# A graph transformer layer: attended values kept in columns and divided there, and the edge layer's messages split in three parts

## The chip, the cores and the metric

The kernel runs on one core of a Trainium2 chip. The metric is the device time of one execution in microseconds (us), as the median of several runs. A core has five engines that run side by side, each through its own queue in order: TensorE (PE, with its weight loads as PEld), VectorE (DVE), ScalarE (ACT), GpSimd (POOL) and SyncE (SP, which only issues transfers here). They wait for each other by semaphores.

## The reference

625 nodes of 512 features go through two mixing layers with random-feature attention and one layer of attention over 10000 edges, each followed by an MLP, and then through a mixture of 16 experts. What the change touches, cut to what matters:

```
# a mixing layer, twice; 8 heads of 64, 256 random features
qp = softmax_kernel(q, proj[i], True)
kp = softmax_kernel(k, proj[i], False)
k_sum = kp.sum(axis=2)
d_inv = 1.0 / jnp.einsum('bhnm,bhm->bhn', qp, k_sum)
ctx = jnp.einsum('bhnm,bhnd->bhmd', kp, v)
o = jnp.einsum('bhmd,bhnm,bhn->bhnd', ctx, qp, d_inv)
x = x + o @ Wo[i] + bo[i]
y = layernorm(x, ln2_g[i], ln2_b[i])
...
# the edge layer
e = jnp.exp(a - mx[dst])
s = jax.ops.segment_sum(e, dst, num_segments=N)
sa = e / s[dst]
msg = v[src] * sa[:, :, None]
agg = jax.ops.segment_sum(msg, dst, num_segments=N).reshape(N, D)
x = agg @ Wo + bo
```

## The kernel before

**Tiling.** The 625 nodes are 5 tiles (T) of 125 (P). "Row form" has nodes on partitions and features along them, 125x512 a tile; "column form" has features on partitions, 4 blocks (KD) of 128, and the 625 nodes along them. A product with a 512x512 weight needs its left side in column form. Each such product is made of three: both factors are split in a high part (rounded to a shorter format by ACT) and a low part (the rest, by a DVE subtraction), and high times high, high times low and low times high are summed. That is the innermost loop of rows_product (L474, matmuls at L480: 12 for one tile of 125 nodes) and of columns_product (L484, L491).

**Banks.** PSUM has 8 banks in two rings of 4. PE fills a bank of ring RV for DVE or of RA for ACT; bank_for waits until the bank's job of four ago is drained, and ready waits for a given job.

**A mixing layer (L = 0 and 1)** makes q, k and v, then the random features, and then walks over the 8 heads, h = 0 to 7 (PE from L648, DVE from L1737, ACT from L1299). For one head PE sums the context (L567, 65 rows: 64 values and, from a column of ones in V1, the sum of the keys' features), DVE copies it out (CTXT, L1739), PE turns it (L574), DVE copies that (CTX, L1743), and attend (L585) multiplies it with the head's turned query features QPT. ACT copies the result, 65 rows in column form, to OCOL (L1303). Later attended_turned (L593) turns it back to row form, and take_o on DVE takes the reciprocal of the 65th value, one per node (REC, L1717, 5 values per partition), and multiplies the 64 others by it into O (L1718), which is the buffer ZB. In between, for the pair of heads to come, PE makes query features (features "qd", L559), DVE finds each row's maximum (q_max, L1683) and the bias (q_bias, L1689), ACT takes the exponential (q_exp, L1283), PE turns the result (queries_turned, L639) and DVE adds a constant (take_queries, L1724). The pair's features come in three groups: after an even head groups 0 and 1, after the following context group 2. DVE also takes the low part of a weight (low_part, L1545) at heads 1, 3 and 5.

After head 7 the 20 blocks of O are turned to column form (transposes "oT", L466), copied out and split by ACT and DVE (from_column_form L1211 to L1218 and L1534, low_columns L1539), and then multiplied with the output weight, five tiles x1 (rows_product, L480). For each tile DVE adds the residual (L1861), takes mean and variance (L1517, L1518), ACT the square root (L1194), DVE its reciprocal (L1522), and normalizes (L1523, into Z). Tiles 0 and 1 are turned for the MLP ("y2") ahead of x1 of tile 3. In layer 0 DVE first splits the edges' exponentials in three (L1851 to L1854) before it takes x1 of tile 0.

**The edge layer (L = 2)** runs over 20 steps j (GP = 20), each a tile of targets and a pair of heads: scores (L684), exponentials, weights, a division of the weights by POOL (L1093), a turn (probs_turned, L696) and gather_messages (L708), whose 128x125 result ACT copies to AGG (L1329, in ZB). Step 4t+3 finishes tile t. After the last step ACT takes the high part of tiles 0 to 3 and then of tile 4 (L1350), DVE the low parts (L1841), and PE makes the five tiles x1.

**Line numbers** are those of the profile. In the changed kernel names stay and lines move.

Of the kernel before, what the change touches and what calls it, by code (L numbers as in the profile page):

```python
# [40 lines left out]
P, T = 125, 5  # L41
# [65 lines left out]
def gps_layer(nc, A, out):  # L107
    ctx = ExitStack()
    with ctx:
# [43 lines left out]
        CTX = sb("CTX", [128, 2, 2, DH + 1])  # L153
# [21 lines left out]
        REC = sb("REC", [P, 2, T])  # L175
# [20 lines left out]
        AGGLOW, AGGHIGH = also("AGGLOW", [128, KD, N], "ZB"), also("AGGHIGH", [128, KD, N], "YT")  # L196
# [5 lines left out]
        OCOL = YTFREE[0:DH + 1, 0:2 * N].rearrange("p (s n) -> p s n", s=2)  # L202
# [11 lines left out]
        O = Z  # L214
# [52 lines left out]

        w_high, w_low, col_high, col_low = sem("w_high"), sem("w_low"), sem("col_high"), sem("col_low")
# [137 lines left out]
        def col_form(tag, L):  # L406

            return 3 * L + (("y1", "y2") if L == GNN else ("y1", "oT", "y2")).index(tag)
# [5 lines left out]
        def z_of(tag, L):  # L414
            return ZG if (tag, L) == ("y2", GNN) else Z
# [19 lines left out]
        def _(pe):  # L435
# [21 lines left out]
            def transposes(tag, L, src, c):  # L457

                t0, t1 = FORMS[c]
                if tag != "oT":  # L460
                    wait(z_ready, z_count(tag, L, t1))
# [12 lines left out]
            def rows_product(job, chunk, t, high=YHIGH, low=YLOW):  # L474

                b = bank_for(RV, job)
                w = chunk % WSLOTS
                for k in range(KD):
# [3 lines left out]
                ins.then_inc(RV.filled, 1)  # L482
# [37 lines left out]
            for L in range(LAYERS):  # L520
# [27 lines left out]
                if L != GNN:  # L548
# [99 lines left out]
                    for h in range(H):  # L648
# [3 lines left out]
                        if h % 2 == 0:  # L652
                            if h:
                                attended_turned(h - 1)
# [7 lines left out]
                        else:  # L662
# [3 lines left out]
                            attended_turned(h - 1)  # L666
# [4 lines left out]
                    attended_turned(H - 1)  # L671
                    ready(RV, ("o", L, H - 1))
# [38 lines left out]

# [1448 lines left out]
```

## Time and profile before

| | us |
|---|---|
| median of 3 runs | 1121.58 |
| lowest and highest | 1120.95, 1121.82 |
| the profiled execution, its own time | 1122.31 |
| span in its trace, first to last instruction | 1120.3 |
| PE busy in the span | 1006.6 (90%) |
| DVE busy | 683.2 (61%) |
| ACT busy | 542.0 (48%) |
| POOL busy | 279.3 (25%) |

Busy time of PE counts matmuls whose ends are modelled, so 90% is not an engine at its peak. The mean granted clock of TensorE is 0.977 of full speed over the span. The chain of waits is followed back from the last instruction, at each step to what released it; idle time of an engine that is not on it costs nothing by itself.

### The profile page before, as it was taken

The numbers are of one execution on the slowest core, as the hardware profiler recorded it, in microseconds if no ns is written. First come the engines' busy times: TensorE is split into PE (matmuls) and PEld (weight loads), VectorE is DVE, ScalarE is ACT, GpSimd is POOL, SyncE is SP. The second block draws the span as 40 slices with busy tenths as digits, with TensorE's granted clock in tenths as the row PEclk, the third lists the DMA queues.
The fourth block names the chain that finished last, engine by engine and source line by source line (L and its number), as shares of the span: only waits on it lengthen the run. The fifth ranks groups of instructions, "written<-read, shape, count | busy, mean of one in ns | idle before, by whom it ended". The sixth has DMA issues, their size and how long they took to land.

```text
span 1120.3 us, 15881 instructions
## 1 busy us (share of the span) xinstructions
PE 1006.6 (90%) x5995; PEld 751.4 (67%) x5995; DVE 683.2 (61%) x1282; ACT 542.0 (48%) x917; POOL 279.3 (25%) x237
## 2 busy tenths in 40 slices
PE   2889879799999999899999988989999898999893
PEld 2866557788878665588889866768888643444341
DVE  7766767767774678573445489958444772444344
ACT  2466534433425664263333479846332223666561
POOL 6102100044433445544441134310000050000004
PEclk9999999899999999999999999989999999999897
DMA  8995401132233121123336546122420786679925
GB/s 248 240 242 185 162 1 38 38 78 49 69 86 96 2 39 3 2 61 81 77 79 154 149 127 160 41 67 76 147 75 1 287 285 200 213 241 371 334 90 166
DMA packets 97627, 141.69 MB, mean 126 GB/s; under 512 B 47524, under 2 KB 47646, under 8 KB 96928
## 3 DMA queue, kind: packets, MB, share of 16 engines
q1 hardware_dynamic: 38942, 84.03, 22.0%
q0 software_dynamic: 49568, 40.52, 16.6%
q10 hardware_dynamic: 9042, 16.13, 4.6%
q8 instruction: 49, 0.80, 0.3%
q14 instruction: 26, 0.21, 0.1%
HBM read 111.58 MB, written 28.88 MB: 125 GB/s over the span
## 4 chain that ended last, share of the span: by engine, by line
PE 67%; DVE 15%; ACT 7%; issue 6%; DMA 2%; POOL 2%; ACTq 1%; SPq 1%; POOLq 0%; DVEq 0%
PE bank L491 20%; PE bank L780 14%; PE bank L480 6%; PE bank L893 5%; PE bank L559 2%; PE bank L907 2%; PE bank L684 2%; PE bank L585 2%; PE bank L696 2%; PE bank L708 2%; PE bank L818 2%; DMA EWS<-in_L_ffn_expert_w_dram 2%; DVE WLOW L1545 1%; PE bank L639 1%; ACT EXPB L1283 1%
## 5 line engine op out<-in xcount | busy, mean ns | idle before, releaser
L1074 POOL DMA_INDIRECT pair_table<-ATTRS,idx x80 | 168.0, 2100 | 303.1 <-DMA pair_table<-ATTRS,idx 201.9
L491 PE MATMUL bank<-YHIGH,WHIGH 128*128 128x314 f32 (+1 forms) x576 | 181.2, 315 | 12.3 <-DVE YLOW L1539 5.3
L491 PE MATMUL bank<-YHIGH,WLOW 128*128 128x314 f32 (+1 forms) x576 | 178.0, 309 | 0.0
L491 PE MATMUL bank<-YLOW,WHIGH 128*128 128x314 f32 (+1 forms) x576 | 178.0, 309 | 0.0
L491 PEld LDWEIGHTS bank<-YHIGH,WHIGH 128*128 128x128 f32 x576 | 110.6, 192 | 16.4 <-issue 11.4
L491 PEld LDWEIGHTS bank<-YLOW,WHIGH 128*128 128x128 f32 x576 | 110.3, 191 | 0.2
L491 PEld LDWEIGHTS bank<-YHIGH,WLOW 128*128 128x128 f32 x576 | 110.2, 191 | 0.0
L1359 ACT ACTIVATE ARENA<-bank,COLS 128x314 f32<-128x314 f32 (+1 forms) x96 | 49.6, 522 | 119.4 <-PE bank L491 119.3
L893 PE MATMUL bank<-EWS,ZB 128*64 x288 | 100.1, 490 | 3.1 <-issue 1.8
L780 PE MATMUL bank<-WHIGH,HTHIGH 128*125 128x512 f32 x240 | 96.2, 401 | 0.0
L780 PE MATMUL bank<-WHIGH,HTLOW 128*125 128x512 f32 x240 | 95.2, 397 | 0.0
L780 PE MATMUL bank<-WLOW,HTHIGH 128*125 128x512 f32 x240 | 95.2, 397 | 0.0
L1545 DVE TENSOR_TENSOR WLOW<-W,WHIGH 128x2048 fp32r<-128x2048 f32 x35 | 81.2, 2321 | 6.0 <-ACT WHIGH L1199 6.0
L1199 ACT CAST WHIGH<-W 128x2048 fp32r<-128x2048 f32 x36 | 68.2, 1909 | 32.3 <-DMA W<-in_L_mix_W_dram 14.8
L893 PEld LDWEIGHTS bank<-EWS,ZB 128*64 128x64 f32 x288 | 38.0, 137 | 56.2 <-issue 56.2
L895 PE MATMUL bank<-EW1B,ZB 128*64 128x384 f32 x216 | 73.0, 488 | 0.0
L1947 DVE TENSOR_TENSOR HTLOW<-ARENA,HTHIGH 128x625 fp32r<-128x625 f32 x48 | 38.3, 806 | 44.0 <-ACT HTHIGH L1383 44.0
L1922 DVE TENSOR_TENSOR MX<-bank,MX 125x512 f32<-125x512 f32 x40 | 27.4, 689 | 51.1 <-PE bank L780 51.1
L907 PE MATMUL bank<-EWS,PROJ 128*64 x108 | 52.0, 619 | 4.2 <-ACT PROJ L1474 4.2
L780 PEld LDWEIGHTS bank<-WHIGH,HTLOW 128*125 128x125 f32 x240 | 44.8, 187 | 11.6
L780 PEld LDWEIGHTS bank<-WHIGH,HTHIGH 128*125 128x125 f32 x240 | 44.9, 187 | 10.8
L780 PEld LDWEIGHTS bank<-WLOW,HTHIGH 128*125 128x125 f32 x240 | 44.9, 187 | 10.7
(345 smaller groups left out, 2136.8 us busy)
## 6 DMA issues: line engine op xcount, KB each, us to landing
EWS<-in_L_ffn_expert_w_dram SPq DMA_DIRECT2D x16, 1536.0 KB, 12.5
W<-in_L_mix_W_dram SPq DMA_DIRECT2D x16, 1024.0 KB, 5.4
EWS<-in_L_ffn_expert_w_dram SPq DMA_DIRECT2D x16, 768.0 KB, 14.7
pair_table<-zero POOLq DMA_DIRECT2D x5, 2441.4 KB, 45.0
ARENA<-pair_table POOLq DMA_DIRECT2D x5, 2187.5 KB, 11.4
W<-in_L_gnn_W_dram SPq DMA_DIRECT2D x8, 1024.0 KB, 5.3
YT<-turn_rows ACTq DMA_DIRECT2D x34, 194.0 KB, 5.4
slot_in<-zero POOLq DMA_DIRECT2D x18, 256.0 KB, 3.8
```

What stands on the lines that cost most here:

```text
L480: ins = pe.matmul(b[0:P, :], X[:, k, t * P:(t + 1) * P], Wp[:, w, k, :], start=(k == 0 and i == 0), stop=(k == KD - 1 and i == 2))
L491: ins = pe.matmul(b[:, 0:n], Wp[:, w, k, m * 128:(m + 1) * 128], X[:, k, n0:n0 + n], start=(k == 0 and i == 0), stop=(k == KD - 1 and i == 2))
L780: ins = pe.matmul(b[0:P, :], X[:, f % 8, t * P:(t + 1) * P], Wp[:, ch % WSLOTS, f % 4, :], start=(f % 4 == 0 and i == 0), stop=(f % 4 == 3 ...
L893: pe.matmul(H_BANK[s][half][0:BLOCK, 0:NI], x_a, EW1[:, bass.ds(slot, 1), k, half * NI:(half + 1) * NI], start=(k == 0), stop=(k == KD - 1))
L895: ins = pe.matmul(H_BANK[s][half][BLOCK:ROWS_TURN, 0:NI], x_b, EW1B[k][:, half * NI:(half + 1) * NI], start=(k == 0), stop=(k == KD - 1))
L907: pe.matmul(O_BANK[0:BLOCK, :], t_a, EW2[:, bass.ds(slot, 1), k, :], start=(k == 0), stop=(k == KI - 1))
L1074: pool.indirect_dma_start(out=pair_table[:, :], out_offset=bass.IndirectOffsetOnAxis(ap=idx[:, j:j + 1], axis=0), in_=VC[:, j, :], in_offs ...
L1199: nc.scalar.copy(WHIGH[:, c % WSLOTS, :, :], weight(c)).then_inc(w_high, 1)
L1359: nc.scalar.activation(HT[:, f % 8, n0 + skip:n0 + n], b[:, skip:n], ACT.Gelu, bias=col("b1", L, f))\
L1545: V.tensor_tensor(WLOW[:, c % WSLOTS, :, :], weight(c), WHIGH[:, c % WSLOTS, :, :].bitcast(F32), ALU.subtract)\
L1922: V.tensor_tensor(dst[:, t, :], b[0:P, :], dst[:, t, :], ALU.add).then_inc(vec_drained, 1)
L1947: V.tensor_tensor(HTLOW[:, f % 8, :], HT[:, f % 8, :], HTHIGH[:, f % 8, :].bitcast(F32), ALU.subtract).then_inc(hid_low, 1)
```

## The change

In the mixing layers the attended values stay in column form. The turned context is copied out in two copies: 64 columns of values, and the column of sums repeated 64 times (CTX, now in a free part of YT). For an even head the values come first, for an odd head the sums, so that attend, now with 128 output rows, has a pair's values on 128 partitions after two heads. ACT copies values to OT and repeated sums to DENP, two copies where one was. ot_part on DVE takes the reciprocal of a pair's 128x625 sums and multiplies OT by it in place; ACT takes the high part (ot_high_part, into HTLOW's place), DVE the low part (ot_low_part, in place). attended_turned, take_o and the "oT" transposes are gone. The last pair's columns come in two parts, 375 and 250 nodes. PE makes the first three of four blocks of x1 for tiles 0 and 1 ahead, and the last block when it is there. The normalized rows go to ZA in the arena.

In the edge layer the high and low parts are made in three pieces, tiles 0 and 1, 2 and 3, and 4, the first two while the last steps still run; PE makes x1 of tiles 0 and 1 at the end of the step loop, in banks of RA, which DVE drains.

```diff
-        OCOL = YTFREE[0:DH + 1, 0:2 * N].rearrange("p (s n) -> p s n", s=2)
+        DENP = YTFREE[:, 0:2 * N].rearrange("p (s n) -> p s n", s=2)
...
+        AGG_PARTS = [(0, 2), (2, 4), (4, T)]
+        OT_PARTS = [(k, 0, N) for k in range(KD - 1)] + [(KD - 1, *columns(c)) for c in range(2)]
...
-                                ins = pe.matmul(b[0:DH + 1, 0:n1 - n0], CTX[:, h % 2, mh, :], QPT[h % 2][:, mh * N + n0:mh * N + n1],
+                                ins = pe.matmul(b[:, 0:n1 - n0], CTX[:, h % 2, mh, :], QPT[h % 2][:, mh * N + n0:mh * N + n1],
...
+                    def early_product(t):
+                        wait(s_drained, 2 * GP)
+                        b = bank_for(RA, ("x1", L, t))
+                        wait(agg_low, agg_part_of(t))
+                        rows_part(b, c0 + 3, t, range(KD), AGGHIGH, AGGLOW).then_inc(act_filled, 1)
...
+                        if j >= GP + 2:
+                            chunk_ready(c0 + 3)
+                            early_product(j - GP - 2)
...
-                    transposes("oT", L, O, 0)
-                    transposes("oT", L, O, 1)
-                    transposes("oT", L, O, 2)
+                    begun = [bank_for(RV, ("x1", L, t)) for t in range(2)]
+                    wait(ot_low, ot_count(L, KD - 1))
+                    for t in range(2):
+                        rows_part(begun[t], c0 + 3, t, range(KD - 1), OHIGH, OLOW)
...
# ACT
-                            nc.scalar.copy(OCOL[:, h % 2, n0:n1], b[0:DH + 1, 0:n1 - n0]).then_inc(act_drained, 1)
+                            at, den_at = DH * (h % 2), DH * (1 - h % 2)
+                            nc.scalar.copy(DENP[at:at + DH, h // 2 % 2, n0:n1], b[den_at:den_at + DH, 0:n1 - n0])
+                            nc.scalar.copy(OT[at:at + DH, h // 2, n0:n1], b[at:at + DH, 0:n1 - n0]).then_inc(act_drained, 1)
...
-                        for at, t0, t1 in ((GP + 1, 0, T - 1), (GP + 2, T - 1, T)):
+                        for at, (t0, t1) in zip((GP - 1, GP, GP + 2), AGG_PARTS):
...
# DVE
-                        then(V.reciprocal(REC[:, h % 2, :], o[:, :, DH]))
-                        V.tensor_tensor(O[:, :, h * DH:(h + 1) * DH], o[:, :, 0:DH],
-                                        REC[:, h % 2, :].unsqueeze(2).to_broadcast([P, T, DH]), ALU.mult).then_inc(vec_drained, 1)
+                    def ot_part(i):
+                        k, n0, n1 = OT_PARTS[i]
+                        wait(act_drained, RA.count(("ocol", L, 2 * k + 1, 0 if n1 < N else 1)))
+                        then(V.reciprocal(DENP[:, k % 2, n0:n1], DENP[:, k % 2, n0:n1]))
+                        V.tensor_tensor(OT[:, k, n0:n1], OT[:, k, n0:n1], DENP[:, k % 2, n0:n1], ALU.mult).then_inc(ot_ready, 1)
...
                         if h % 2 == 0:
-                            if h:
-                                take_o(h - 1)
                             take_context()
                             for i in range(3):
                                 take_queries(h + 1, i)
+                            if h:
+                                ot_part(h // 2 - 1)
+                            if h + 2 == H:
+                                ot_low_part(0)
+                                ot_low_part(1)
...
-                    take_o(H - 1)
+                    ot_low_part(2)
+                    ot_part(3)
+                    ot_part(4)
+                    ot_low_part(3)
+                    ot_low_part(4)
```

Three places in the engines' queues. First DVE at head 2 of a mixing layer, from the copy of the context (YT is CTXT) to the maxima of the next pair. Before:

```order
L1739 COPY YT<-bank 65x256
L1717 RECIPROCAL REC<-bank 125x5
L1718 TENSOR_TENSOR ZB<-bank,REC 125x5x64
L1743 COPY CTX<-bank 128x130
L1724 TENSOR_SCALAR TRB<-bank 128x500 x2
L1724 TENSOR_SCALAR TRB<-bank 128x250
L1683 TENSOR_REDUCE QM<-bank 125x2 x2
```

And after, where the YT of L1774 and L1775 is CTX and that of L1742 is DENP:

```order
L1768 COPY YT<-bank 65x256
L1774 COPY YT<-bank 128x2x64
L1775 COPY YT<-bank 128x2x64
L1753 TENSOR_SCALAR TRB<-bank 128x500 x2
L1753 TENSOR_SCALAR TRB<-bank 128x250
L1742 RECIPROCAL YT<-YT 128x625
L1743 TENSOR_TENSOR ZB<-ZB,YT 128x625
L1708 TENSOR_REDUCE QM<-bank 125x2 x2
```

A reciprocal of 5 values per partition and its product leave their place ahead of the CTX copy, and one of 625 values with its product stands between take_queries and q_max. The same holds at head 4, and at head 6 two ot_low_part follow instead of q_max.

Second DVE from head 7's context to the end of the heads. Before:

```order
L1739 COPY YT<-bank 65x256
L1743 COPY CTX<-bank 128x130
L1717 RECIPROCAL REC<-bank 125x5
L1718 TENSOR_TENSOR ZB<-bank,REC 125x5x64
L1717 RECIPROCAL REC<-bank 125x5
L1718 TENSOR_TENSOR ZB<-bank,REC 125x5x64
L1534 COPY YT<-bank 128x250 x2
L1539 TENSOR_TENSOR YLOW<-YT,YHIGH 128x4x250
```

And after, where HTLOW is OHIGH and AGGLOW is OLOW:

```order
L1768 COPY YT<-bank 65x256
L1774 COPY YT<-bank 128x2x64
L1775 COPY YT<-bank 128x2x64
L1748 TENSOR_TENSOR AGGLOW<-ZB,HTLOW 128x625
L1742 RECIPROCAL YT<-YT 128x375
L1743 TENSOR_TENSOR ZB<-ZB,YT 128x375
L1742 RECIPROCAL YT<-YT 128x250
L1743 TENSOR_TENSOR ZB<-ZB,YT 128x250
L1748 TENSOR_TENSOR AGGLOW<-ZB,HTLOW 128x375
L1748 TENSOR_TENSOR AGGLOW<-ZB,HTLOW 128x250
```

The copies and subtractions of the column form of O are gone, and the last pair's two reciprocals stand ahead of its two low parts.

Third PE at the last two steps of the edge layer. Before:

```order
L708 MATMUL bank<-TRB,V 64x125 x10
L696 MATMUL bank<-ident,YT 125x125 x10
L708 MATMUL bank<-TRB,V 64x125 x10
L480 MATMUL bank<-WHIGH,AGGHIGH 125x512
L480 MATMUL bank<-WLOW,AGGHIGH 125x512
L480 MATMUL bank<-WHIGH,AGGLOW 125x512
```

And after:

```order
L710 MATMUL bank<-TRB,V 64x125 x10
L698 MATMUL bank<-ident,YT 125x125 x10
L491 MATMUL bank<-WHIGH,AGGHIGH 125x512
L491 MATMUL bank<-WLOW,AGGHIGH 125x512
L491 MATMUL bank<-WHIGH,AGGLOW 125x512
...
L710 MATMUL bank<-TRB,V 64x125 x10
L491 MATMUL bank<-WHIGH,AGGHIGH 125x512
```

The 12 matmuls of x1 of tile 0 (three rows of them shown) now stand ahead of the last gather_messages, those of tile 1 behind it.

## Rows read from the trace of the kernel before

**Rows 1.** The page: the chain that ended last, shares by engine.

```profile
PE 67%; DVE 15%; ACT 7%; issue 6%; DMA 2%; POOL 2%; ACTq 1%; SPq 1%; POOLq 0%; DVEq 0%
```

**Rows 2.** Chain of waits, layer 0, heads 0 and 1: start us, us, what.

```profile
98.65 2.11 PE bank L585 x8
...
105.17 0.70 PE bank L559 x4
105.87 0.27 PE bank L574 x2
106.14 0.56 PE bank L593 x5
...
106.72 0.21 DVE REC L1717
...
106.95 0.49 DVE ZB L1718
...
109.29 0.66 PE bank L639 x4
```

**Rows 3.** Timeline of DVE, layer 0: start, us, instruction, [idle before, releaser].

```profile
118.75 1.29 DVE L1683 TENSOR_REDUCE QM<-bank 125x2 f32<-125x512 f32 x2 [2.21 <-PE bank L559]
...
154.41 0.42 DVE L1739 COPY YT<-bank 65x256 f32<-65x256 f32 x1 [3.32 <-PE bank L567]
```

**Rows 4.** DVE groups by form: count, then busy us, mean ns, idle before.

```profile
L1947 DVE TENSOR_TENSOR HTLOW<-ARENA,HTHIGH 128x625 fp32r<-128x625 f32 x48 | 38.3, 806 | 44.0 <-ACT HTHIGH L1383 44.0
...
L1743 DVE COPY CTX<-bank 128x130 f32<-128x130 f32 x16 | 4.6, 290 | 6.2 <-PE bank L574 6.2
...
L1522 DVE RECIPROCAL rstd<-sd 125x1 f32<-125x1 f32 x25 | 4.1, 163 | 9.1 <-ACT sd L1194 9.1
...
L1812 DVE RECIPROCAL rden<-rden 125x2 f32<-125x2 f32 x20 | 3.3, 165 | 0.7
...
L1717 DVE RECIPROCAL REC<-bank 125x5 f32<-125x5 f32 x16 | 3.0, 189 | 7.3 <-PE bank L593 7.3
...
L1571 DVE TENSOR_TENSOR rstd_z<-mv,rstd 125x5 f32<-125x5 f32 x1 | 0.2, 166 | 0.0
```

**Rows 5.** Stretches: bounds, length, busy us (count) by engine, granted clock, DMA.

```profile
162.00:165.00 3.00, 0.31 (x3) 0.08 (x2) 2.18 (x4) 2.02 (x9) 0.00 (x0) 1.00 0.00 0
165.00:168.30 3.30, 3.15 (x8) 2.46 (x9) 2.59 (x6) 2.35 (x4) 0.00 (x0) 0.52 0.00 0
```

**Rows 6.** Timeline of ACT and DVE after head 7, layers 0 and 1.

```profile
157.97 0.36 ACT L1303 COPY YT<-bank 65x250 f32<-65x250 f32 x1 [0.38 <-PE bank L585]
...
167.54 0.49 DVE L1851 CAST EXPB<-ATTRS 125x640 bf16<-125x640 f32 x1
...
169.44 0.83 DVE L1854 TENSOR_TENSOR EXPB<-EXPB 125x640 bf16<-125x640 f32 x1
...
175.03 0.55 DVE L1523 TENSOR_SCALAR ZB<-MX,mv,rstd 125x512 f32<-125x512 f32 x1
...
458.65 0.36 ACT L1303 COPY YT<-bank 65x250 f32<-65x250 f32 x1 [0.38 <-PE bank L585]
...
475.32 0.55 DVE L1523 TENSOR_SCALAR ZB<-MX,mv,rstd 125x512 f32<-125x512 f32 x1
```

**Rows 7.** Timeline of all engines at the end of the edge layer's steps.

```profile
734.08 1.35 PE L696 MATMUL bank<-ident,YT 125*125 125x125 f32 x10
...
735.99 1.29 PE L708 MATMUL bank<-TRB,V 125*64 125x125 f32 x20 [0.56 <-ACT TRB L1335]
...
737.66 2.83 DVE L1841 TENSOR_TENSOR AGGLOW<-ZB,AGGHIGH 128x2000 fp32r<-128x2000 f32 x2 [1.77 <-ACT AGGHIGH L1350]
737.82 0.61 ACT L1350 CAST AGGHIGH<-ZB 128x500 fp32r<-128x500 f32 x1
...
745.61 0.69 DVE L1861 TENSOR_TENSOR XN<-bank,XN 125x512 f32<-125x512 f32 x1 [5.12 <-PE bank L480]
```

**Rows 8.** Chain of waits: the edge layer's first three tiles x1.

```profile
740.05 11.09 PE bank L480 x36
```

More of the change, by code:

```diff
@@ L406, in col_form, with agg_part_of, ot_count @@
         def col_form(tag, L):
-            return 3 * L + (("y1", "y2") if L == GNN else ("y1", "oT", "y2")).index(tag)
+            return 2 * L + ("y1", "y2").index(tag)
+        AGG_PARTS = [(0, 2), (2, 4), (4, T)]
+        def agg_part_of(t):
+            return [t < t1 for _, t1 in AGG_PARTS].index(True) + 1
+        OT_PARTS = [(k, 0, N) for k in range(KD - 1)] + [(KD - 1, *columns(c)) for c in range(2)]
+        def ot_count(L, parts):
+            return len(OT_PARTS) * L + parts
         Z_ORDER = [("y1", 0), ("y2", 0), ("y1", 1), ("y2", 1), ("y1", 2), ("y2", 2), ("yf", 0)]
@@ L459, in transposes @@
                 t0, t1 = FORMS[c]
-                if tag != "oT":
-                    wait(z_ready, z_count(tag, L, t1))
+                wait(z_ready, z_count(tag, L, t1))
                 for k in range(KD):
@@ L472, in column_form_ready, with rows_part @@
                 wait(col_low, 3 * col_form(tag, L) + 2 + c)
-            def rows_product(job, chunk, t, high=YHIGH, low=YLOW):
-                b = bank_for(RV, job)
+            def rows_part(b, chunk, t, ks, high, low):
                 w = chunk % WSLOTS
-                for k in range(KD):
+                for k in ks:
                     for i, (X, Wp) in enumerate(high_low(high, low, WHIGH, WLOW)):
@@ L481, in rows_product @@
                                         start=(k == 0 and i == 0), stop=(k == KD - 1 and i == 2))
-                ins.then_inc(RV.filled, 1)
+                return ins
+            def rows_product(job, chunk, t, high=YHIGH, low=YLOW):
+                rows_part(bank_for(RV, job), chunk, t, range(KD), high, low).then_inc(RV.filled, 1)
             def columns_product(ring, job, chunk, m, c):
@@ L1291, in k_exp, with ot_high_part @@
                         ins.then_inc(kexp_done, 1)
+                    def ot_high_part(i):
+                        k, n0, n1 = OT_PARTS[i]
+                        wait(ot_ready, ot_count(L, i + 1))
+                        nc.scalar.copy(OHIGH[:, k, n0:n1], OT[:, k, n0:n1]).then_inc(ot_high, 1)
                     q_exp(0, 0)
@@ L1306, in _ @@
                                 q_exp(h // 2 + 1, g)
+                        if h % 2 == 0 and h:
+                            ot_high_part(h // 2 - 1)
                         if h % 2 and h + 3 < H:
@@ L1756, in _ @@
                             take_context()
-                            take_o(h - 1)
                             if h + 1 < H:
@@ L1859, in _ @@
                         low_columns("y2", L, 0)
-                    b = fill_of(("x1", L, t))
-                    V.tensor_tensor(dst[:, t, :], b[0:P, :], dst[:, t, :], ALU.add).then_inc(vec_drained, 1)
-                    wait(vec_drained, drained[0])
+                    if L == GNN and t < 2:
+                        wait(act_filled, RA.count(("x1", L, t)))
+                        V.tensor_tensor(dst[:, t, :], RA.bank(("x1", L, t))[0:P, :], dst[:, t, :], ALU.add).then_inc(act_drained, 1)
+                        wait(act_drained, RA.count(("x1", L, t)))
+                    else:
+                        b = fill_of(("x1", L, t))
+                        V.tensor_tensor(dst[:, t, :], b[0:P, :], dst[:, t, :], ALU.add).then_inc(vec_drained, 1)
+                        wait(vec_drained, drained[0])
                     if t == T - 2:
```

72 lines of the change are left out of this document (35 added, 37 removed).

## The prediction

> **What bounds the kernel now.** I read three things in this order: the page's chain, the chain of waits inside a mixing layer with the timelines of DVE and PE beside it, and the stretches with their granted clock. The page gives PE 67% of the chain and DVE 15% [rows 1]. The change works on the second: DVE's links. Between attend (L585, 98.65) and the next head's turned queries (L639, 109.29) the chain of waits hops from PE to DVE to ACT and back [rows 2]: nobody is the bound for long, and what one engine adds at a hop, the layer pays. So DVE's idle time there is the cover for all new DVE work, and there are two kinds of it per mixing layer: 2.21 us ahead of q_max at even heads, and 3.32 us ahead of head 7's context copy [rows 3]. After head 7 the path is turn, copy, split, product, and it reaches the normalized tile 1, on which PE waits before x1 of tile 3, at 175.58 in layer 0 and 475.87 in layer 1. That is 17.6 and 17.2 us after the end of attend, which I call E (157.95 and 458.63) [rows 6]. In the edge layer PE waits from its last gather_messages (ends 737.28) to 740.05 for the low parts, and its first 12 products then run slow, so that DVE gets x1 of tile 0 only at 745.61 [rows 7, 8].
>
> **The price of a reciprocal.** The change lives on one number, and the trace holds it only in miniature. take_o inverted 5 values per partition, once per node. Now each sum is repeated on 64 partitions and lies along the columns, so one instruction inverts 625 values per partition. A plain DVE operation of two inputs takes 166 ns for 5 values and 806 ns for 625, which is 1.03 ns a value [rows 4]. The reciprocals do not follow that line: 163 ns for 1 value, 165 for 2, 189 for 5 [rows 4]. Two to five is 24 ns for 3 values, 8.0 ns each; one to five is 26 ns for 4, 6.5 ns each. By the plain line the three extra values would have cost 3 ns. I take 8.0, since one and two values may lie on a floor: 165 ns + 623 x 8.0 ns = 5.15 us for 625 values, 3.15 for 375, 2.15 for 250. Its ends are 6.5 ns (4.2 us for 625) and, as the other side, the plain rate (0.8 us). The Trainium skill speaks against the change at this point: "VectorE: DVE Perf Modes", in "Walkthrough: the 8-slice pipeline in each mode", has the reciprocal as an iterative divide with a repeat count of 8. With the page's 0.96 GHz an estimate is 8.3 ns a value, 5.4 us for 625, and the sum below would be about 1.5 us higher; the 8.0 ns of the trace agrees with it.
>
> **Heads 1, 3 and 5 get shorter.** Before, from the end of the context's turn (106.14) to the turned queries (109.29) was 3.15 us: attended_turned 0.56, reciprocal 0.21, product 0.49, then q_max, bias and q_exp [rows 2]. Those three go. The context is copied out in two copies of 128 values instead of one of 130 (0.29 [rows 4]), so 0.5 in place of 0.3. But then attend (2.11 [rows 2]) stands ahead of the turned queries, and 0.5 + 2.11 is 2.6. Gain 0.5 each, 1.5 a layer. The attend itself costs the same: its 128 rows in place of 65 are parallel, only columns are streamed. ACT's second copy of each part (0.36 [rows 6]) and its three high parts lie in idle time of ACT, whose own wait for attend or q_bias was longer at each even head; if that cover failed it would cost 0.7 at a head.
>
> **Heads 2 and 4 get longer.** ot_part stands between take_queries and q_max. It is 5.15 + 0.8 = 5.95 us, cover is 2.21 [rows 3], and q_max is on the chain: +3.75 each, 7.5 a layer. Queued behind it are q_max and q_bias, and for those wait ACT's q_exp and PE's third group.
>
> **Head 6.** ot_part(2) and two low parts of 0.8 are 7.55 us against 3.32 of cover [rows 3]: +4.2. Behind them waits head 7's context copy, and PE's turn, attend and all partial products behind that. The heads together: -1.5 + 7.5 + 4.2 = **+10.2 us a mixing layer**.
>
> **After head 7** the new path is on DVE. The first part (375 nodes) is drained about at E. Reciprocal 3.15, product 0.55, reciprocal 2.15, product 0.42 (products at 1.03 ns a value over the 166 ns of 5), low part 0.55: E + 6.8. PE has made its 18 early products by then (36 take 11.09 us, of which the slow first 12 some 5.3 [rows 7, 8], so 12 take 2.9 at full clock and 18 take 4.3; nearly twice that in a slow stretch, which only just doesn't fit). Three more, 0.7: x1 of tile 0 at E + 7.5. Tiles 0 and 1 then take DVE 5.3 us (170.27 to 175.58 [rows 6]): E + 12.8 against 17.2, **-4.4 in layer 1**. In layer 0 the three-way split of the exponentials, 2.7 us (167.54 to 170.27 [rows 6]), comes after the last low part at E + 7.25 and is no longer covered: E + 15.3 against 17.6, **-2.3 in layer 0**.
>
> **The edge layer.** High and low parts of tiles 0 to 3 move under the last steps; one low part of about 1.2 us ahead of a bank copy costs 0.3 there. Early product 0 starts at about 735.75, right after the last turn (734.08 + 1.35 + 0.3), ends at 738.55; the last gather_messages 1.29, ACT's copy 0.25, high part 0.61, low part 0.65 follow [rows 7]: DVE takes tile 0 at 741.3 where it was 745.61, and PE, with tile 1 ahead, stays ahead of it. **-4.4**. Here PE no longer stands idle, so I expect no fall of the clock. If it fell, product 0 would take 5.2 us and 1.9 would be left of the gain.
>
> **The clock.** After 2.8 us without work for PE (162.3 to 165.1) the granted clock is 0.52 of full speed for the next 3.3 us, and PE makes 8 matmuls there (3.15 us of records) where full speed would make 13 [rows 5]. That is the lower of the two levels, 1.2 GHz. The change makes gaps of 3.3 to 4.5 us in PE's row at heads 2/3, 4/5 and 6/7 of both layers, all longer than that one, six in all. Behind each come the third feature group, the turn and attend, about 3 us of PE work, most of it on the chain. A slow stretch that covers 2 to 3.3 us of it costs 0.8 to 1.5. I take 0.85 on average with one in six or so missing: **+5 us**; the ends are 0 and 9. The Trainium skill, "TensorE: Matmul & The Clock Gate", section "HAM oscillation — how this bites in real kernels", describes just that, a loop whose waits send each turn's work back to the slow clock; by it all six fall, by a clock that holds the +5 goes.
>
> **The sum.** Layer 0: +10.2 - 2.3 = +7.9. Layer 1: +10.2 - 4.4 = +5.8. Edge layer -4.4. Clock +5. Total +14.3 on the profiled execution's 1122.3, which is 1136.6; the median of the runs is 0.7 under that execution, so **1136**. All later stages follow PE and shift as a whole: the expert weights' transfers are released by PE's last x2 product, so they move with it.
>
> **Rivals.**
> 1. *The reciprocal streams like any other operation*, and the kernel gets faster. The place is ot_part; the price 0.8 us for 625 values instead of 5.15. Then ot_part is 1.6 and fits the 2.21, and head 6's 3.2 fit the 3.32: the heads give -1.5 a layer. After head 7 the low parts are done at E + 2.5, PE runs through from E and has x1 of tile 0 at E + 5: z of tile 1 at 10.3 (-6.9) and, with the split, 10.9 (-6.7). With the edge layer -21 in all: 1100. Between its sum and mine the time passes that of before at about 5 ns a value with the clock term, at 6 without it. For it: 163 and 165 ns for 1 and 2 values show no slope. Against it: the 189 ns, over 16 instructions, beside 166 for a plain operation of 5. The same page of the Trainium skill ("Mode 1× (REGULAR) — the baseline") gives one result per cycle for the plain mode; the 5-value row does not fit it. A price between, 4 ns, gives about 1111.
> 2. *The clock holds.* PE's gaps are cut up by head 3's context sums. Then +9.3: 1131.
> 3. *The low price, 6.5 ns, and the clock holds.* ot_part 5.0: heads +7.4 a layer, tails -5.3 and -3.2, edge -4.4: +1.9, 1123.5. The gains and the cost nearly cancel.
> 4. *Everything slow.* Each gap's slow stretch costs the full 1.5, PE's 18 early products run slow into the wait, and the edge layer's clock falls too (-1.9 only): about +21, 1142.
>
> **Chances.** Forecast 0.50, rival 1 with its middle price 0.14, rival 2 0.14, rival 3 0.12, rival 4 0.10. Range: leaving out rival 1 and the top of rival 4, 1121 to 1145. Faster by over 0.2% (2.2 us, about what a measurement of this kernel can tell from no change): rival 1 and a little of rival 3, 0.17. Within 0.2%: most of rival 3, 0.08. Slower: 0.75.
>
> **What the profile of the changed kernel would show.** The row of RECIPROCAL 128x625, six times, near 5.15 us (0.8 for rival 1), and those of 375 and 250 near 3.15 and 2.15. DVE without idle time ahead of q_max at heads 2 and 4, and PE waiting 3 us or more for q_exp there. Clock levels of half behind those gaps for the forecast, full for rival 2. x1 of tile 0 some 7.5 us after the end of attend in layer 1. In the edge layer the last gather_messages behind 12 products, and the add of tile 0 some 4.4 us nearer to the last steps. Wrong would be: a reciprocal under 5 ns a value, or ACT's doubled copies on the chain.

## The result, and the profile after

| | before | after |
|---|---|---|
| median, us | 1121.70 (4 runs) | 1132.94 (4 runs, 1130.18 to 1134.89) |
| ratio | | 1.0097, 95% interval 1.0070 to 1.0123 |
| span of the profiled execution | 1120.3 | 1128.4 (its own time 1130.18) |
| DVE busy | 683.2 (61%) | 710.3 (63%) |
| granted clock over the span | 0.977 | 0.971 |

The changed kernel is about 1% slower, 3 us less than forecast. The chain by engine, which answers to [rows 1]:

```profile
PE 62%; DVE 19%; ACT 6%; issue 6%; DMA 4%; POOL 1%; SPq 1%; ACTq 1%; POOLq 0%; DVEq 0%
```

DVE has 4 points more of the chain. DVE's groups by form say what it does with them (count, then busy us, mean ns, idle before), beside [rows 4]:

```profile
L1742 DVE RECIPROCAL YT<-YT 128x625 f32<-128x625 f32 x6 | 24.3, 4054 | 0.0
L1742 DVE RECIPROCAL YT<-YT 128x375 f32<-128x375 f32 x2 | 5.0, 2501 | 6.4 <-ACT ZB L1326 6.4
L1743 DVE TENSOR_TENSOR ZB<-ZB,YT 128x625 f32<-128x625 f32 x6 | 4.9, 810 | 0.2
...
L1748 DVE TENSOR_TENSOR AGGLOW<-ZB,HTLOW 128x625 fp32r<-128x625 f32 x6 | 4.6, 802 | 0.0
L1742 DVE RECIPROCAL YT<-YT 128x250 f32<-128x250 f32 x2 | 3.4, 1709 | 0.0
```

From 375 to 625 values a reciprocal takes 1553 ns more, 6.2 ns a value; the product on the same 625 values takes 0.81 us. Now the timeline at head 2 of layer 0, all engines: the place where [rows 3] had 2.21 us without work for DVE.

```profile
114.95 1.59 DVE L1753 TENSOR_SCALAR TRB<-bank 128x500 f32<-128x500 f32 x3
...
116.46 4.05 DVE L1742 RECIPROCAL YT<-YT 128x625 f32<-128x625 f32 x1
...
120.55 0.81 DVE L1743 TENSOR_TENSOR ZB<-ZB,YT 128x625 f32<-128x625 f32 x1
121.28 1.28 DVE L1708 TENSOR_REDUCE QM<-bank 125x2 f32<-125x512 f32 x2
...
122.88 3.03 ACT L1299 ACTIVATE EXPB<-bank,NQ 125x256 f32<-125x256 f32 x8 [4.31 <-DVE NQ L1714]
...
124.59 1.22 PE L574 MATMUL bank<-PROJ,QK 64*125 64x256 f32 x4 [2.44 <-ACT EXPB L1299]
...
126.80 4.45 PE L600 MATMUL bank<-TRB,YT 128*128 128x375 f32 x8 [0.58 <-DVE YT L1775]
```

The wait is handed on link by link: q_max starts behind ot_part, ACT waits 4.31 us for the bias, PE 2.44 us for ACT's banks. The last row is a second cost: this attend takes 4.45 us, where attends at full clock take 2.27 to 2.37. The stretches (length, busy us and count by engine, granted clock, DMA share, GB/s) show why: full clock before the wait (first row), and the lower level after it, here and at five other places.

```profile
117.00:123.00 6.00, 5.15 (x30) 2.97 (x28) 5.93 (x6) 1.65 (x5) 6.00 (x12) 1.00 0.99 348
124.00:130.80 6.80, 5.63 (x14) 3.42 (x15) 3.27 (x9) 4.28 (x11) 0.60 (x2) 0.51 1.01 359
137.60:141.00 3.40, 3.40 (x11) 2.17 (x9) 3.40 (x4) 0.38 (x1) 0.00 (x0) 0.54 0.00 0
...
165.00:168.40 3.40, 2.82 (x6) 1.66 (x6) 1.21 (x3) 0.00 (x0) 0.00 (x0) 0.52 0.02 5
...
434.50:438.10 3.60, 3.36 (x6) 2.12 (x7) 2.73 (x6) 1.93 (x6) 1.78 (x2) 0.54 0.12 2
455.00:458.50 3.50, 3.06 (x5) 1.84 (x6) 2.80 (x7) 1.80 (x5) 2.21 (x1) 0.54 0.14 6
472.00:478.70 6.70, 5.03 (x11) 3.37 (x12) 2.91 (x6) 0.94 (x3) 3.87 (x2) 0.53 0.11 1
```

After head 7 of layer 0, DVE and PE (from head 7's attend to the normalized tile 1):

```profile
165.59 3.83 PE L600 MATMUL bank<-TRB,YT 128*128 128x375 f32 x8 [0.58 <-DVE YT L1775]
...
169.47 2.50 DVE L1742 RECIPROCAL YT<-YT 128x375 f32<-128x375 f32 x1 [3.22 <-ACT ZB L1326]
...
172.47 1.71 DVE L1742 RECIPROCAL YT<-YT 128x250 f32<-128x250 f32 x1
...
175.15 0.49 PE L491 MATMUL bank<-WHIGH,HTLOW 128*125 128x512 f32 x1 [1.53 <-DVE AGGLOW L1748]
...
177.35 0.83 DVE L1894 TENSOR_TENSOR EXPB<-EXPB 125x640 bf16<-125x640 f32 x1
...
178.09 0.68 DVE L1906 TENSOR_TENSOR MX<-bank,MX 125x512 f32<-125x512 f32 x1
...
182.94 0.55 DVE L1548 TENSOR_SCALAR ARENA<-MX,mv,rstd 125x512 f32<-125x512 f32 x1
```

PE waits only 1.53 us between its early and its last partial products, and the exponentials' split now stands ahead of tile 0's add (178.09), as forecast. The end of the edge layer, all engines, beside [rows 7]:

```profile
745.69 1.18 DVE L1855 TENSOR_TENSOR AGGLOW<-ZB,AGGHIGH 128x1000 fp32r<-128x1000 f32 x1
...
748.53 1.36 PE L698 MATMUL bank<-ident,YT 125*125 125x125 f32 x10
...
749.64 0.47 PE L491 MATMUL bank<-WHIGH,AGGHIGH 128*125 128x512 f32 x1
...
752.63 1.29 PE L710 MATMUL bank<-TRB,V 125*64 125x125 f32 x20
...
755.51 0.69 DVE L1902 TENSOR_TENSOR XN<-bank,XN 125x512 f32<-125x512 f32 x1
```

From the last turn to tile 0's add it was 734.08 to 745.61, 11.53 us; now it is 748.53 to 755.51, 6.98. PE waits for no other engine from 749.64 on, and the granted clock is 1.00 from 748.0 to 755.0. Before, the first products stood in this stretch:

```profile
738.40:745.20 6.80, 5.15 (x12) 4.10 (x13) 2.09 (x2) 1.32 (x2) 0.00 (x0) 0.51 0.59 157
```

**Where the time is.** Cut at three events, each layer gives two lengths: "heads", from the start of head 0's attend to the start of head 7's, and "tail", from there to DVE's normalize of tile 1. "Edge" runs from layer 1's to the add of tile 0 in the edge layer. All are differences of start times in the timelines; what a slow attend of head 7 costs counts in the tail.

| us | heads L0 | tail L0 | heads L1 | tail L1 | edge | sum of the four |
|---|---|---|---|---|---|---|
| before | 57.12 | 19.42 | 56.45 | 19.02 | 270.29 | 152.01 |
| after | 66.70 | 17.35 | 66.68 | 15.48 | 265.88 | 166.21 |
| edge part alone | 57.13 | 19.44 | 56.40 | 19.09 | 265.93 | 152.06 |
| mixing layers alone | 68.64 | 17.33 | 66.31 | 15.47 | 269.08 | 167.75 |
| copies for reciprocals | 57.76 | 12.43 | 55.35 | 12.22 | 267.03 | 137.76 |
| two thirds of each reciprocal | 60.50 | 14.70 | 59.27 | 14.18 | 266.10 | 148.65 |
| PE's waits filled | 65.73 | 16.01 | 63.38 | 14.20 | 267.16 | 159.32 |
| logarithm on ACT | 56.67 | 14.31 | 55.98 | 13.55 | 268.76 | 140.51 |
| the same, tables early | 56.66 | 13.02 | 55.93 | 12.28 | 266.34 | 137.89 |
| the same, low_part moved | 54.69 | 13.03 | 54.70 | 12.22 | 266.12 | 134.64 |
| row form, low_part moved | 53.70 | 19.43 | 53.75 | 19.20 | 266.05 | 146.08 |

After against before: heads +9.6 and +10.2, tails -2.1 and -3.5, edge -4.4: +9.8. The span grew by 8.1, so outside these stretches 1.7 was won, which no part of the change accounts for: the length after tile 0's add is 374.7 before, 374.7 with the edge part alone and 372.9 after. Each row of the table is one profiled execution. That of the changed kernel is the fastest of its four, so the medians differ from those before by 11.2 us where the spans differ by 8.1, and the table can't say where those 3 us lie.

### The profile page after: what moved, and what is told of

It is laid out like the page before. It is cut to its first block, busy times and chain, and to the rows that moved or that the text cites. A ratio compares the mean times of both kernels' runs of the same rounds, so it can differ in the third digit from the quotient of the medians.

```text
span 1128.4 us, 15641 instructions
## 1 busy us (share of the span) xinstructions
PE 1003.1 (89%) x5875; PEld 748.9 (66%) x5875; DVE 710.3 (63%) x1279; ACT 554.2 (49%) x930; POOL 281.0 (25%) x237
## 4 chain that ended last, share of the span: by engine, by line
PE 62%; DVE 19%; ACT 6%; issue 6%; DMA 4%; POOL 1%; SPq 1%; ACTq 1%; POOLq 0%; DVEq 0%
PE bank L506 18%; PE bank L796 14%; PE bank L909 5%; PE bank L491 4%; DVE YT L1742 3%; PE bank L600 3%; PE bank L923 2%; PE bank L686 2%; DMA W<-in_L_mix_W_dram 2%; PE bank L698 2%; PE bank L710 2%; DVE TRB L1753 2%; PE bank L834 2%; DVE WLOW L1570 2%; PE bank L574 2%
## 5 line engine op out<-in xcount | busy, mean ns | idle before, releaser
L506 PE MATMUL bank<-YHIGH,WHIGH 128*128 128x314 f32 (+1 forms) x576 | 181.3, 315 | 11.2 <-DVE YLOW L1564 5.5
L574 PE MATMUL bank<-PROJ,QK 64*125 64x256 f32 x320 | 45.0, 401 | 14.7 <-ACT EXPB L1299 8.4
L600 PE MATMUL bank<-TRB,YT 128*128 128x375 f32 (+1 forms) x128 | 47.8, 528 | 4.7 <-DVE YT L1775 4.7
```

What stands on the lines that cost most here:

```text
L506: ins = pe.matmul(b[:, 0:n], Wp[:, w, k, m * 128:(m + 1) * 128], X[:, k, n0:n0 + n], start=(k == 0 and i == 0), stop=(k == KD - 1 and i == 2))
L574: ins = pe.matmul(two[e][0:P, m0:m0 + NF], x[r0:r0 + DH, hp, t * P:(t + 1) * P], PROJ[r0:r0 + DH, L % 2, e, :], start=True, stop=True)
L600: ins = pe.matmul(b[:, 0:n1 - n0], CTX[:, h % 2, mh, :], QPT[h % 2][:, mh * N + n0:mh * N + n1], start=(mh == 0), stop=(mh == 1))
```

## The experiments

**The two halves of the change.** First the kernel before with the edge layer's part, then the changed kernel without it. Cut:

```diff
-                        for at, t0, t1 in ((GP + 1, 0, T - 1), (GP + 2, T - 1, T)):
+                        for at, (t0, t1) in zip((GP - 1, GP, GP + 2), AGG_PARTS):
...
+                        if j >= GP + 2:
+                            chunk_ready(c0 + 3)
+                            early_product(j - GP - 2)
```

> The kernel before with the edge layer's part of the change alone: three pieces of high and low parts, x1 of tiles 0 and 1 early, drained from RA. My theory (the parts add up, each is felt at its own place): the add of tile 0 comes about 4.5 us earlier after the last steps, nothing else moves, the whole 4 to 5 us faster than before, ratio near 0.996. Rival (the gain is given back later, at the experts' transfers or by a fall of the clock that the early products bring elsewhere): the local gain shows, the whole is within 1.5 us of before.

Measured: 1118.89 (12 runs) beside 1122.74 for the kernel before, ratio 0.9961 (0.9940 to 0.9982).

> The changed kernel with the edge layer's part taken back. My theory: it is the changed kernel plus 4.5 us, 14 to 16 us over before (ratio 1.012 to 1.015), with the same two mixing layers (+7.6 and +6.7 up to tile 1's normalized rows). Rival: the two parts do not add up, and it stays under 1.009.

Measured: 1135.86 (4 runs), ratio 1.0122 (1.0091 to 1.0153). The halves are -0.4% and +1.2%, together what the whole shows; the edge part is a gain of its own, 4.4 us in the table, and the mixing layers are the loss.

**No reciprocal.** DENP is copied in place of being inverted, so the values are not divided by their sums.

```diff
-                        then(V.reciprocal(DENP[:, k % 2, n0:n1], DENP[:, k % 2, n0:n1]))
+                        then(V.tensor_copy(DENP[:, k % 2, n0:n1], DENP[:, k % 2, n0:n1]))
```

> The changed kernel in which every reciprocal of the column sums is a plain copy of the same size, so the attended values are multiplied by the sums and not divided; all else is as in the changed kernel. My theory (the reciprocal's 6.3 ns a value is what costs): the copies take 0.5 us or less for 625 values, head 2's and 4's gap ahead of q_max holds them, PE's long gaps go and with them the slow clock behind them: 1100 to 1103, 19 to 22 us under before. Rival (the doubled copies on ACT and DVE, and the longer path of attend, cost as well): over 1108. Rival (the clock falls all the same): 1106 to 1110 with slow stretches at heads 3, 5 and 7.

Measured: 1097.85 (4 runs), ratio 0.9772 (0.9743 to 0.9801). This is the forecast's rival 1 made real, and its 1100 came near, in part by chance. Of the 22.3 us between this span and that of the kernel before (1098.0 and 1120.3), 17.5 are in the table's columns: tails -7.0 and -6.8, the edge stretch -3.3, and heads +0.6 and -1.1 where the rival had -1.5 each. Another 6.3 came behind tile 0's add of the edge layer, where the edit stands nowhere (1.7 were lost ahead of the heads). Some 300 us behind that add PE waits 3.4 to 4.1 us for ACT in each of the other kernels, and not in this one; whether that comes from its other values or from its timing, no run tells. PE's timeline of this kernel at the same head 2 has no wait, and the attend runs at 2.37:

```profile
121.10 2.37 PE L582 MATMUL bank<-ARENA,V 125*65 125x256 f32 x10
123.40 0.70 PE L574 MATMUL bank<-PROJ,QK 64*125 64x256 f32 x4
124.03 0.34 PE L589 MATMUL bank<-ident,YT 65*128 65x65 f32 x2
124.95 2.37 PE L600 MATMUL bank<-TRB,YT 128*128 128x375 f32 x8 [0.58 <-DVE YT L1775]
```

Ten instructions of one kind are all that differs between this kernel and the changed one. They are 32.7 us of DVE's busy time there and 4.2 here (0.48, 0.36 and 0.28 each), 28.5 less. The medians differ by 35 us, but the four stretches in which these instructions stand by 28.5, and of those the next run gives about 7 to the clock. So some 20 us of the reciprocals' price lay on the path and the rest in idle time of DVE; with what it costs in clock it is the change's whole sign.

**PE's waits filled.** The changed kernel with idle matmuls (context products of 65 rows into the bank of the next turn, not used) ahead of the third feature group of heads 3, 5 and 7.

```diff
+                        for i in range(n):
+                            pe.matmul(b[0:DH + 1, 0:NF], V1[:, i % T, h, :], KP[:, h, i % T, :], start=True, stop=True)
...
+                            filled = filler(h, {1: 0, 3: 6, 5: 6, 7: 7}[h]) if h > 1 else None
```

> The changed kernel with idle matmuls (6 of 256 columns at heads 3 and 5, 7 at head 7, of operands that are there, into a bank that the context's turn overwrites) where PE waits for q_exp and for head 7's context. They do nothing for the result. My theory (the waits let the clock fall, and the slow stretches behind them cost about 7 us in both layers, as attend took 4.3, 4.0, 4.0 and 3.8 us in place of 2.2): attend takes 2.2 us at these heads and the whole is 5 to 8 us under the changed kernel, near 1126. Rival (the slow stretches fall into time in which PE has slack): the clock holds and the whole changes by less than 2 us. Rival (the fillers themselves delay): slower than the changed kernel.

Measured: 1126.36 (12 runs), ratio 1.0037 (1.0012 to 1.0061): 6.6 us faster than the changed kernel by doing more work. The intervals of the two ratios don't overlap, and the table has 6.9. The stretch that was at 0.51, in this kernel:

```profile
124.00:130.80 6.80, 6.22 (x34) 4.18 (x33) 4.97 (x13) 5.53 (x14) 0.00 (x0) 1.00 0.01 2
```

The attends' groups say the same: x64 of 375 columns have a mean of 628 ns in the changed kernel, 513 with the filler and 501 with copies. One stayed slow here (136.64, 3.62 us), at layer 0's head 4, where no filler was put and PE waits 2.15 us. So 6.6 is not all of what the clock costs.

**A cheaper reciprocal.** Each inverts two thirds of its columns, and the other third of the values is divided by nothing but multiplied by the plain sums.

```diff
+                        n2 = n0 + (n1 - n0) * 2 // 3
+                        then(V.reciprocal(DENP[:, k % 2, n0:n2], DENP[:, k % 2, n0:n2]))
```

> The changed kernel, but each reciprocal inverts only the first two thirds of its columns (416 of 625, 250 of 375, 166 of 250), the rest of the sums stay as they are. That is a price of 4.4 ns a value where the full one measured 6.5: 2.74 us for 416 values by the slope of 6.26 ns. It tells whether the time falls in proportion or in steps. By DVE's cover: heads 2 and 4 have 2.74 + 0.81 us of work against 2.21, +1.34 each, head 6 2.74 + 0.81 + 1.6 against 3.32, +1.8; after head 7 1.70 and 1.18 in place of the 0.35 and 0.28 of copies, +2.3; that is 6.8 a layer on the 1097.85 of the run with copies: 1111.4 if the clock holds everywhere (the prediction's middle price gave 1111). Theory of the clock (PE's waits of about 2 us for q_exp in place of 3.4 no longer bring it down, or only at some places): 1111 to 1115. Rival (it falls at the same places): attends of about 4 us at heads 3, 5 and 7 again, 1118 to 1120. Rival of proportion (two thirds of the way from the copies to the full reciprocal, 35 us): 1121.

Measured: 1117.82 (9 runs), ratio 0.9957 (0.9936 to 0.9979). That number alone would say that the clock fell everywhere, and it would be misread. PE's timeline:

```profile
128.66 0.70 PE L574 MATMUL bank<-PROJ,QK 64*125 64x256 f32 x4 [1.13 <-ACT EXPB L1299]
129.29 0.34 PE L589 MATMUL bank<-ident,YT 65*128 65x65 f32 x2
130.22 2.37 PE L600 MATMUL bank<-TRB,YT 128*128 128x375 f32 x8 [0.58 <-DVE YT L1776]
...
137.96 0.34 PE L589 MATMUL bank<-ident,YT 65*128 65x65 f32 x2 [2.15 <-DVE YT L1769]
...
139.22 3.95 PE L600 MATMUL bank<-TRB,YT 128*128 128x375 f32 x8
...
163.87 0.34 PE L589 MATMUL bank<-ident,YT 65*128 65x65 f32 x2 [2.05 <-DVE YT L1769]
164.79 2.37 PE L600 MATMUL bank<-TRB,YT 128*128 128x375 f32 x8 [0.58 <-DVE YT L1776]
...
462.57 0.34 PE L589 MATMUL bank<-ident,YT 65*128 65x65 f32 x2 [2.05 <-DVE YT L1769]
463.49 4.03 PE L600 MATMUL bank<-TRB,YT 128*128 128x375 f32 x8 [0.58 <-DVE YT L1776]
```

With a wait of 1.13 us ahead of it the attend stays fast; of 16 attends two are slow, where the changed kernel has six. The two stand behind waits of 2.15 and 2.05 us, and the same 2.05 in layer 0 left its attend fast: near that length the wait alone doesn't tell. The table's sum is 10.9 over the run with copies, against 13.6 expected. The rest of the 18.8 us between the two spans lies outside the stretches: head 0's attend starts at 104.29, 4.1 later than with copies (98.3 to 101.8 in the other kernels), and 4.6 come behind the edge layer, where the run with copies is the exception. No part of the edit stands ahead of head 0, and this kernel's runs spread over 7 us too. What stands is that the time doesn't rise in proportion to the reciprocal: from none to two thirds the four stretches gain 10.9, the last third adds 17.6.

**The reciprocal on another engine.** The division as exp(-ln(sum)): ACT takes the logarithm where it copied the sums, and the exponential in place after the odd head; DVE multiplies only.

```diff
-                            nc.scalar.copy(DENP[at:at + DH, h // 2 % 2, n0:n1], b[den_at:den_at + DH, 0:n1 - n0])
+                            nc.scalar.activation(DENP[at:at + DH, h // 2 % 2, n0:n1], b[den_at:den_at + DH, 0:n1 - n0], ACT.Ln).then_inc(den_ln, 1)
...
+                                wait(den_ln, 2 * (H * L + h) + c + 1)
+                                d = DENP[:, h // 2 % 2, n0:n1]
+                                nc.scalar.activation(d, d, ACT.Exp, scale=-1.0).then_inc(act_drained, 1)
...
-                        then(V.reciprocal(DENP[:, k % 2, n0:n1], DENP[:, k % 2, n0:n1]))
```

> The changed kernel with the reciprocal taken off DVE: where ACT copied the sums out of the bank it takes their logarithm (same instruction count), and after each odd head it takes exp of minus that, in place (128x375 and 128x250), so that DVE's ot_part is the product alone. All of ACT's table loads are set by hand, as many as before, with one table that serves both functions in the mixing layers. Theory (the reciprocal's DVE time is the cost, and ACT has the room): DVE has even less to do than in the run with copies in place of reciprocals (1097.85), ACT gets 5 x 0.83 us a pair group more in its own idle time; on the path only the last pair's exp of 375 (0.47) and 250 (0.36), which take the place of DVE's copies of 0.35 and 0.28: 1096 to 1100, about 22 to 25 below the kernel before. Rival (ACT becomes the bound: its exps of 0.83 at heads 1, 3 and 5 delay the third q_exp or the copies that free the banks): up to 0.8 at each of 6 heads, 0.5 at each tail: 1103 to 1105. Rival 2 (the columns themselves cost, not their reciprocal): would stay near 1130; already unlikely.

Measured: 1114.98 (6 runs), ratio 0.9921 (0.9887 to 0.9955): 15 us over the expectation, and not for its rival's reason, since the heads took 56.7 and 56.0, as good as with copies. The tails and the edge stretch were 1.3 to 1.9 longer each than with copies, 4.9 of the 16.2 us between the spans; 3.3 lie between the two mixing layers' stretches, and 6.8 behind the edge layer. ACT's group of table loads, here and (second fence) in the next run:

```profile
L1182 ACT ACT_TABLE_LOAD x17 | 21.8, 1283 | 67.9 <-DVE mv L1565 44.6 <-DVE mv L1613 9.5 <-DVE zero L2066 5.3
```

The loads, written by hand, stood behind the semaphore wait of the instruction that needs them. The next run has them ahead of it.

```diff
             def std(n, t):
+                need(ACT.Sqrt)
                 wait(var_ready, moment_count(n, t + 1))
```

> As the run with logarithm and exponential on ACT (1114.98, span 1114.2), but each of ACT's table loads stands ahead of the wait of the instruction that needs it, as in the changed kernel, not behind it. In the run before, those loads (1.28 us each, 17 of them) show 67.9 us of idle time ahead of them with the layers' normalization, DVE mv and DVE COLS as releasers, where the changed kernel's L1210 loads show 0.1. Theory (the 17 us over the run with copies come from the placing of the loads, not from ACT's work in the heads, whose pitches were the same 8.25 to 8.7 us): some 10 to 13 of the 17 loads leave the path, 13 to 16 us less: 1098 to 1102. Rival (ACT's added exp of 0.93 a pair and the longer tail are the cost): the layers' tails stay 1.3 to 1.9 longer than with copies and the sum is 1108 to 1114.

Measured: 1102.65 (5 runs), ratio 0.9820 (0.9794 to 0.9845).

```profile
L1182 ACT ACT_TABLE_LOAD x17 | 21.8, 1283 | 9.9 <-issue 8.4 <-DVE PRM L1965 1.2
L1192 ACT ACTIVATE YT<-bank 64x375 f32<-64x375 f32 x16 | 7.6, 477 | 24.7 <-PE bank L601 24.5
L1192 ACT ACTIVATE YT<-YT 128x375 f32<-128x375 f32 x8 | 4.1, 517 | 0.1
L1192 ACT ACTIVATE YT<-YT 128x250 f32<-128x250 f32 x8 | 3.3, 413 | 0.1
```

The same 17 loads of 1.28 us now begin while ACT would be idle. The profiled executions differ by 8.1 us in their spans (1114.2 and 1106.1): 5.0 in the tails and the edge stretch and 3.6 between the layers, less 0.5 behind them. The medians differ by 12.3; the profiled execution here is the slowest of its five. The logarithm of 375 columns (477 ns) costs what the copy did (466), and the exponentials are 0.93 us a pair of heads where DVE's reciprocal was 4.05. This is the change's structure with its expensive link replaced: about 20 us faster than the kernel before, 30 than the changed one.

**DVE's idle time as cover.** In row form (the kernel before with the edge part) low_part, 2.28 us, moves from behind heads 1, 3 and 5 to the place ahead of q_max at heads 0, 2 and 4.

```diff
                             for i in range(3):
                                 take_queries(h + 1, i)
+                            if h in (0, 2, 4):
+                                low_part(WPER * L + {0: 3, 2: 4, 4: 5}[h])
...
-                        if h in (1, 3, 5):
-                            low_part(WPER * L + {1: 3, 3: 4, 5: 5}[h])
```

> The kernel before with the edge layer's part of the change (1118.9 in the run with that alone), and in the mixing layers DVE's low_part of a weight (128x2048, 2.28 us) moved from behind heads 1, 3 and 5 to the idle 2.21 us ahead of q_max at heads 0, 2 and 4. It tells whether that idle time is cover: theory (yes: work there is free up to 2.2 us, and behind the odd heads it was on the path): DVE's copy of the next head's context, which starts right behind low_part at 113.67 with no idle time, comes earlier; PE's steps from head 1 to head 2 shrink from 8.87 to about 8.0 us between the starts of attend, so 0.8 at each of six places, less 0.1 each for 2.28 against 2.21: 1114 to 1116. Rival (the next wait, ACT's copies or PE's own work, stands right behind and takes the gain): 1118 to 1119. Rival 2 (low_part's reads and writes slow what runs beside it there): up to 1121.

Measured: 1111.79 (6 runs) beside 1123.61, ratio 0.9894 (0.9865 to 0.9924). DVE's timeline at the same place:

```profile
114.16 0.42 DVE L1757 COPY YT<-bank 65x256 f32<-65x256 f32 x1 [1.21 <-PE bank L576]
...
116.99 2.28 DVE L1563 TENSOR_TENSOR WLOW<-W,WHIGH 128x2048 fp32r<-128x2048 f32 x1
119.25 1.29 DVE L1701 TENSOR_REDUCE QM<-bank 125x2 f32<-125x512 f32 x2
```

The context copy now waits for PE, not for DVE's queue, and low_part fills the 2.21 us. The heads lose 3.4 and 2.7 against the table's row of the edge part; 0.8 per place was expected, layer 0 got 0.7 more, as the subtraction behind head 3 is covered too. So the prediction's premise, that this idle time is the cover and that its size is 2.2 us, holds from both sides: 2.28 us of work in it are free, 4.86 are not.

Last, both together: logarithm on ACT, tables early, and the moved low_part.

> The kernel of the run beside it, and low_part of a weight (2.28 us on DVE) moved ahead of q_max at heads 0, 2 and 4, as in the run of the moved low_part (which gained 7 us in row form). There ot_part's product of 0.81 now stands too at heads 2 and 4, so 3.1 us of work meets 2.21 us of idle time. Theory (idle time ahead of q_max is the only cover): head 0 gains 0.9 a layer, heads 2 and 4 gain 0.9 behind the odd head and lose 0.9 ahead of q_max, layer 0 gains 0.8 more for the subtraction at head 3: 2 to 4 us under the run beside it. Rival (DVE does not bind at the odd heads once take_o is gone): 0 to 2 us slower than it.

Measured: 1101.42 (4 runs), ratio 0.9817 (0.9790 to 0.9845), the fastest of those that compute the whole. The four stretches lose 3.2 us as expected; the medians, 1.2 apart, don't resolve it.

## Why the prediction came out as it did

**The price of a reciprocal: the step that failed, in size.** The prediction took 8.0 ns a value, for 5.15 us; measured were 4.05, 2.50 and 1.71 us, 6.2 ns a value, below even its low end of 6.5 (4.2 us). The prediction's step that failed is this reading of [rows 4]. From the new rows the line is 163 ns for one value and 6.24 for each further one: (4054 - 163) / 624. For five values it gives 188, where the row has 189; for two it gives 169, where the row has 165. The two-value row lies under the line, and the prediction began its steeper slope there, on the argument that one and two values may lie on a floor. The slope from one to five was the better one. The estimate from "VectorE: DVE Perf Modes" of the Trainium skill (repeat count of 8, 8.3 ns) disagrees with the trace, and the trace decides: 6.24 ns a value, three quarters of it. Three reciprocals at 1.1 us less and the tails' two at 1.1 less together are 4.4 a layer, 8.8 in all.

**Heads 2, 4 and 6: right in mechanism.** With the measured price the cover's arithmetic gives 4.05 + 0.81 - 2.21 = 2.65 at heads 2 and 4, and 4.05 + 0.81 + 1.52 - 3.32 = 3.06 at head 6. Where the clock holds, the steps show it: with PE's waits filled, the attends of heads 2 and 3 are 10.82 us apart, where those of heads 0 and 1 are 8.24 apart, 2.58 more. Its heads 6 and 7 are 8.71 apart, against 5.67 in the kernel before: 3.04 more.

**Heads 1, 3 and 5: a gain of 0.4, not 0.5.** From head 0's attend to head 2's it was 98.49 to 115.39, 16.90; it is 98.89 to 115.39, 16.50. 128 rows in attend cost nothing, as said: 2.27 and 2.37 at full clock, against 2.27 and 2.32. ACT's doubled copies didn't show.

**The clock: right sign and nearly the places, too small in size.** Lower-clock stretches stand behind the waits, as said, but the waits are not as long as said: 2.44 us at heads 3 and 5 (with one exception, below) and 3.36 at head 7, where the prediction had 3.3 to 4.5, all longer than the 2.8 of [rows 5]. The clock fell behind 2.44 all the same. The slow attends take 3.8 to 4.5 us in place of 2.37, so a place costs about 1.5 and in the longest more, where the prediction took 0.85, for +5; it had the slow stretches end after 3.3 us, and two of the six last 6.7 and 6.8. One place was elsewhere: layer 0's head 5 has a wait of only 0.88 us and a fast attend, and its head 4, behind DVE's low_part and subtraction, has the slow one (137.87, 3.96 us) behind a wait of 2.15. In the run of the mixing layers alone it is the other way round: head 4's attend takes 2.27 behind the same 2.15, and head 5 has the wait of 2.44 and the slow attend (3.97). The four stretches give the whole as a remainder: heads of +7.2 a layer by the corrected prices (2.65 twice, 3.06, less 1.2) against +9.9 measured, and tails of -3.4 and -5.5 by the corrected prices against -2.1 and -3.5: 5.4 and 3.3, together 8.7. Filling the waits gave back 6.9 of it by the table. So rival 2 (the clock holds) is ruled out, though its 1131 is nearer to 1132.94 than the forecast, and the upper end of the clock's term, 9, was near. The Trainium skill's "TensorE: Matmul & The Clock Gate", section "HAM oscillation — how this bites in real kernels", says that waits send the work behind them back to the slow clock; the trace agrees behind the waits of 2.44 and 3.36 us (0.51 and 0.52), does not behind the shorter ones of 0.88 and 1.13, where the attend took 2.37, and goes both ways behind 2.05 and 2.15.

**Tails and edge layer.** The tails' order of work was as told, and their size is off by the two errors above, which cancel in part: -2.1 and -3.5 against -2.3 and -4.4. The edge layer was -4.4 forecast and -4.4 measured, with no fall of the clock (1.00, where it was 0.51 before).

**The sum.** Three terms missed: the reciprocals by 8.8 too much, the clock by 3.7 and the odd heads by 0.6 too little. That is +14.3 - 8.8 + 3.7 + 0.6 = +9.8, the table's sum. It closes because the clock's 3.7 is a remainder; what is measured of the clock is the 6.9 of the filled waits, with one slow place left. That the forecast of 1136 is only 3 us from 1132.94 is in part luck: the misses offset each other.

**Rivals 1, 3 and 4.** Rival 1's time of 1100 was near for its premise (1097.85), with 6.3 us of help from behind the edge layer, and the premise was wrong. Its middle price of 4 ns gave 1111; at 4.4 ns the runs gave 1117.82. Rival 3, with nearly the measured price and a clock that holds, gave 1123.5: what it lacked is the clock, 8.7 us. Rival 4 had the full 1.5 us of each slow stretch right; but PE's early products were done in time (PE still waits 1.53 and 0.55 us for the last low part), and the edge layer's clock held.

## What to carry to other kernels

Price an operation such as a reciprocal by its values per partition, and take its slope over the widest span of sizes that the trace has; repeating a divisor on 64 partitions makes the instruction count small and the time long. Compare that with DVE's idle time link by link: what doesn't fit comes back on another engine as a wait, and on TensorE as a slower clock behind the wait. A structure that loses by one operation may win once that operation stands on an engine that idles there, and a gap found while costing someone's change can be filled with other work: the moved low_part brought 7 us and changes no arithmetic.

## What the runs showed of the hardware

The reciprocal's time is a straight line from 1 to 625 values per partition, 163 ns and 6.24 ns a value, six times the 1.03 ns of a product of two inputs. A copy of the same 625 values within SBUF takes 476 ns. A logarithm on ACT costs as much as a copy there. A load of ACT's table takes 1.28 us wherever it stands, and 17 of them ahead of or behind a wait differ by 12.3 us in the medians (1114.98 to 1102.65) and by 8.1 in the profiled spans. And extra matmuls can make a kernel faster, by 6.6 us here.
